# Cross-attention: heads in pairs on 64-row tiles, with maximum, reciprocal and normalisation once per pair

## What was changed

A pair of heads (2h, 2h+1) is now the unit. y is kept as high half (YH) and rest (YL) with one head in rows 0 to 63 and the other in rows 64 to 127, so a query product serves two heads at once. A score matmul uses 64 rows, one head's half, and the two heads' matmuls alternate, into two PSUM banks; high x high, high x rest and rest x high are done, and rest x rest falls away. Score buffers grow from two banks to four; the query and value products share one bank (psF) where they had three. The maximum, the reciprocal and the normalisation are each one instruction per pair. GpSimd splits x and the context (before: ScalarE the high half, VectorE the rest). The output copy is shared 4 to 4 (before: 5 by ScalarE, 3 by VectorE). Turning, copying and the value product come two slots later.

```diff
-    TURN, COPY, ADD = 3, 3, 7
-    Y_AT = (2, 3, 6, 7)
-    RS_ = 2
+    TURN, COPY, ADD = 5, 5, 9
+    Z_AT, Y_AT = (0, 2), (4, 6)
+    X_SPLIT, C_SPLIT = 0, 3
+    RS_ = 4
...
-    DV = (2, 4, 7)
+    DV = (0, 2, 4, 6)
...
             def slot(it, k, first, last):
                 q, hh = divmod(k, 8)
-                if k < 16:
-
-                    pe.wait_ge(y_ready, it * 8 + (4 * q + hh // 2 + 1))
+                if k < 16 and hh % 2 == 0:
+
+                    pe.wait_ge(c_split, it * 2 + (q + 1))
+                    pe.wait_ge(y_ready, it * 4 + (2 * q + hh // 4 + 1))
                     if not first or k >= RS_:
-                        pe.wait_ge(exp_done, it * 16 + (k - RS_ + 1))
+                        pe.wait_ge(exp_done, it * 16 + (k - RS_ + 2))
                     for ib in range(2):
-                        for n, c in enumerate((CHI, CLO)):
-                            mm = pe.matmul(psS[k % RS_][:, ib * NKEY:(ib + 1) * NKEY],
-                                           r(Y[:, q, hh, ib * P:(ib + 1) * P]), r(c[:, q, :]), start=n == 0, stop=n == 1)
+                        for n, (y, c) in enumerate(((YH, CHI), (YH, CLO), (YL, CHI))):
+                            for d in range(2):
+                                mm = pe.matmul(psS[(k + d) % RS_][:, ib * NKEY:(ib + 1) * NKEY],
+                                               r(rows(y, d)[:, q, hh // 2, ib * P:(ib + 1) * P]), r(rows(c, d)[:, q, :]),
+                                               start=n == 0, stop=n == 2)
                     mm.then_inc(sim_ready, 1)
-                    if hh in (0, 1):
-                        pe.wait_ge(y_ready, it * 8 + (4 * q + 2 + hh))
-                        for n, c in enumerate((CHI, CLO)):
-                            mm = pe.matmul(psY[hh][:, :], r(c[:, q, hh * P:(hh + 1) * P]), r(NS_[:, :]),
-                                           start=n == 0, stop=n == 1)
-                        mm.then_inc(z_psum, 1)
+                    if hh in Z_AT:
+                        z_piece(it, q, Z_AT.index(hh))
                     if hh in Y_AT and not (last and q == 1):
                         y_piece(it + q, 1 - q, Y_AT.index(hh), True)
...
+            def split_x(it, q, wait):
...
+                pool.tensor_tensor(r(XH[:, q, :]), XX[:, q, :], one[:, :].broadcast_to((P, NKEY)), ALU.mult).then_inc(split_own, 1)
+                pool.wait_ge(split_own, it * 4 + (2 * q + 1))
+                pool.tensor_tensor(r(XL[:, q, :]), XX[:, q, :], XH[:, q, :], ALU.subtract).then_inc(x_split, 1)
...
             def slot(it, k, first, last):
-                pool.wait_ge(ri_ready, it * 16 + (k + 1))
-                pool.tensor_tensor(E[:, k % RE, :, :], E[:, k % RE, :, :],
-                                   RI[:, k % RE, :].unsqueeze(2).broadcast_to((P, 2, NKEY)), ALU.mult).then_inc(norm_done, 1)
+                q, hh = divmod(k, 8)
+                if hh == X_SPLIT and not (last and q == 1):
+                    split_x(it + q, 1 - q, not (first and q == 0))
+                if hh == C_SPLIT and not (last and q == 1):
+                    split_c(it + q, 1 - q, not (first and q == 0))
+                if k % 2 == 0:
+                    pool.wait_ge(ri_ready, it * 8 + (k // 2 + 1))
+                    pair = E[:, k % RE:k % RE + 2, :, :]
+                    pool.tensor_tensor(pair, pair, RI[:, k % RE:k % RE + 2, :].unsqueeze(3).broadcast_to((P, 2, 2, NKEY)),
+                                       ALU.mult).then_inc(norm_done, 1)
...
-                    dve.wait_ge(sim_ready, it * 16 + (k + 1))
-                    dve.tensor_reduce(NM[:, k % RE, :], psS[k % RS_][:, :].rearrange("p (i j) -> p i j", i=2), AX.X,
-                                      ALU.max, negate=True).then_inc(max_ready, 1)
+                    if k % 2 == 0:
+                        dve.wait_ge(sim_ready, it * 8 + (k // 2 + 1))
+                        dve.tensor_reduce(NM[:, k % RE:k % RE + 2, :],
+                                          psS2[k % RS_ // 2][:, :, :].rearrange("p h (i j) -> p h i j", i=2), AX.X,
+                                          ALU.max, negate=True).then_inc(max_ready, 1)
...
-                t = k - 1
-                if (not first or t >= 0) and t < 16:
-                    dve.wait_ge(exp_done, it * 16 + (t + 1))
-                    dve.reciprocal(RI[:, t % RE, :], RS[:, t % RE, :]).then_inc(ri_ready, 1)
+                t = k - 2
+                if (not first or t >= 0) and t < 16 and t % 2 == 0:
+                    dve.wait_ge(exp_done, it * 16 + (t + 2))
+                    dve.reciprocal(RI[:, t % RE:t % RE + 2, :], RS[:, t % RE:t % RE + 2, :]).then_inc(ri_ready, 1)
```

More of the change, by code:

```diff
@@ L1098, in cross_attention @@
     r = lambda ap: ap.bitcast(F32R)
-    TURN, COPY, ADD = 3, 3, 7
-    Y_AT = (2, 3, 6, 7)
-    RS_ = 2
+    TURN, COPY, ADD = 5, 5, 9
+    Z_AT, Y_AT = (0, 2), (4, 6)
+    X_SPLIT, C_SPLIT = 0, 3
+    RS_ = 4
     RE, RA = 8, 8
+    PAIRS = HEADS // 2
     WQ = sb("WQ", [P, 4, HD])
@@ L1107, in cross_attention @@
     bout = sb("bout", [HD, 1])
+    one = sb("one", [P, 1])
+    one_ready = sem("one_ready")
     hi_m = sb("hi_m", [P, HEADS * HD])
-    MS = sb("MS", [P, HEADS, 2, HD])
+    MS = sb("MS", [P, HEADS * HD])
     NS_ = sb("NS_", [P, HEADS * HD])
@@ L1116, in cross_attention @@
     CLO = sb("CLO", [P, 2, NKEY])
-    Y = sb("Y", [P, 2, HEADS, NKEY])
+    YH = sb("YH", [P, 2, PAIRS, NKEY])
+    YL = sb("YL", [P, 2, PAIRS, NKEY])
     Z = sb("Z", [P, 2, 2, HEADS * HD])
@@ L1124, in cross_attention @@
     ps = lambda n, w=BW: ctx.enter_context(nc.psum_tensor(n, [P, w], F32))
-    psY = [ps("psY0"), ps("psY1"), ps("psY2")]
-    psS = [ps(f"psS{i}x") for i in range(RS_)]
+    psF = ps("psF")
+    psS2 = [ctx.enter_context(nc.psum_tensor(f"psS{i}x", [P, 2, BW], F32)) for i in range(RS_ // 2)]
+    psS = [psS2[i // 2][:, i % 2, :] for i in range(RS_)]
     psA = [ps("psA0"), ps("psA1")]
     psU = ps("psU", NKEY)
-    psM, psN = (psY[0], psS[1]), (psY[1], psY[2])
+    psM, psN = (psF, psS[1]), (psS[2], psS[3])
     w_in = sem("att_weights")
@@ L1136, in cross_attention @@
     c_in = [sem("ctx_rows0"), sem("ctx_rows1")]
-    hi_ready = sem("hi_ready")
-    lo_ready = sem("lo_ready")
+    split_own = sem("halves_own")
+    x_split = sem("x_halves_ready")
+    c_split = sem("ctx_halves_ready")
     y_psum = sem("y_in_psum")
@@ L1143, in cross_attention @@
     z_ready = sem("z_ready")
-    sim_ready = sem("scores_in_psum")
+    sim_ready = sem("score_pairs_in_psum")
     max_ready = sem("maxima_ready")
@@ L1154, in cross_attention @@
     out_part = sem("outputs_half_read")
-    DV = (2, 4, 7)
+    DV = (0, 2, 4, 6)
     by_dve = lambda hh: sum(1 for v in DV if v <= hh)
     ITER = NB // 2
-    LAST = 16 * ITER
     def at_wait(eng, it, k):
@@ L1195, in load @@
                 if wait:
-                    sp.wait_ge(lo_ready, it * 2 + (q - 1))
+                    sp.wait_ge(x_split, it * 2 + (q - 1))
+                    sp.wait_ge(c_split, it * 2 + (q - 1))
                 for half in range(2):
@@ L1226, in _ @@
             mm.then_inc(wprep_pe, 1)
-            pe.wait_ge(wprep, 14)
+            pe.wait_ge(wprep, 10)
             def y_piece(it, q, p, wait):
                 if p == 0:
[L1232 to L1240, removed]
+                    pe.wait_ge(x_split, it * 2 + (q + 1))
+                    if wait:
+                        pe.wait_ge(z_ready, it * 4 + 2 * q)
+                else:
+                    pe.wait_ge(y_ready, it * 4 + (2 * q + 1))
@@ L1241, in y_piece @@
                 for d in range(2):
                     for n, x in enumerate((XH, XL)):
-                        mm = pe.matmul(psY[(2 + p) % 3][:, d * NKEY:(d + 1) * NKEY],
-                                       r(MS[:, 2 * p + d, :, :].rearrange("p a c -> p (a c)")), r(x[:, q, :]),
-                                       start=n == 0, stop=n == 1)
+                        mm = pe.matmul(psF[:, d * NKEY:(d + 1) * NKEY], r(MS[:, (2 * p + d) * P:(2 * p + d + 1) * P]),
+                                       r(x[:, q, :]), start=n == 0, stop=n == 1)
@@ L1246, in y_piece, with z_piece @@
                 mm.then_inc(y_psum, 1)
+            def z_piece(it, q, jb):
+                if jb == 0:
+                    pe.wait_ge(y_ready, it * 4 + (2 * q + 2))
+                else:
+                    pe.wait_ge(z_ready, it * 4 + (2 * q + 1))
+                for n, c in enumerate((CHI, CLO)):
+                    mm = pe.matmul(psF[:, :], r(c[:, q, jb * P:(jb + 1) * P]), r(NS_[:, :]), start=n == 0, stop=n == 1)
+                mm.then_inc(z_psum, 1)
             def slot(it, k, first, last):
@@ L1255, in slot @@
                     for ib in range(2):
-                        for n, c in enumerate((CHI, CLO)):
-                            mm = pe.matmul(psS[k % RS_][:, ib * NKEY:(ib + 1) * NKEY],
-                                           r(Y[:, q, hh, ib * P:(ib + 1) * P]), r(c[:, q, :]), start=n == 0, stop=n == 1)
```

(92 more changed lines are left out.)

## The computation

```python
q = jnp.einsum('oc,bcn->bon', Wq, x)
kv = jnp.einsum('oc,bcm->bom', Wkv, context)
k, v = jnp.split(kv, 2, axis=1)
q, k, v = (split_heads(q), split_heads(k), split_heads(v))
sim = jnp.einsum('bhdi,bhdj->bhij', q, k)
attn = jax.nn.softmax(sim, axis=-1)
out = jnp.einsum('bhij,bhdj->bhid', attn, v)
out = jnp.transpose(out, (0, 1, 3, 2)).reshape(b, HIDDEN, -1)
return jnp.einsum('oc,bcn->bon', Wout, out) + bout[None, :, None]
```

## Baseline

| what | value |
|---|---|
| time, median of 3 runs | 1404.67 us (1404.22 to 1406.1) |
| profiled execution, its own time | 1406.58 us |
| its span in the profile | 1404.6 us |
| TensorE matmul busy | 1180.9 us (84%) |
| TensorE weight load busy | 929.9 us (66%) |
| VectorE busy | 888.0 us (63%) |
| ScalarE busy | 638.7 us (45%) |
| GpSimd busy | 546.3 us (39%) |

### One profiled run, no edit

How to read it: one execution, slowest core, us unless ns; L and a number is a source line. 1 busy time by engine, 2 the same in 40 slices (tenths; PEclk the granted TensorE clock), 3 DMA queues, 4 the chain that set the end, 5 groups by cost and what they waited for, 6 DMA issues and landing times. The chain is left out here.

```text
span 1404.6 us, 28554 instructions
## 1 busy us (share of the span) xinstructions
PE 1180.9 (84%) x9904; PEld 929.9 (66%) x9904; DVE 888.0 (63%) x1878; ACT 638.7 (45%) x1855; POOL 546.3 (39%) x691
## 2 busy tenths in 40 slices
PE   6993787888857389999999999999591999999994
PEld 3542565676634277777777777777491888888883
DVE  2386565445375688888888888888618444444445
ACT  1540111111010288888888888888521222222222
POOL 2135847465225045555555555555345500000000
PEclk9895565766557599999999999999855999999997
DMA  3000000000020300000000000000070000000001
GB/s 90 0 0 1 1 2 2 2 3 2 2 64 1 94 20 16 22 15 15 15 15 22 15 15 15 17 21 1 0 128 0 1 0 1 1 0 0 1 0 60
DMA packets 41675, 24.00 MB, mean 17 GB/s; under 512 B 22784, under 2 KB 41536, under 8 KB 41600
## 3 DMA queue, kind: packets, MB, share of 16 engines
q1 hardware_dynamic: 41600, 22.96, 6.4%
HBM read 16.66 MB, written 2.10 MB: 13 GB/s over the span
## 5 line engine op out<-in xcount | busy, mean ns | idle before, releaser
L1360 POOL TENSOR_TENSOR E<-E,RI 128x512 f32<-128x512 f32 x256 | 269.5, 1063 | 291.2 <-DVE RI L1410 286.7
L1275 PE MATMUL psA<-ident,E 128*128 128x128 f32 x1024 | 154.3, 273 | 0.2 <-POOL E L1360 0.2
L1861 DVE TENSOR_TENSOR HT<-SG,e 128x512 f32<-128x512 f32 (+1 forms) x68 | 46.7, 687 | 155.6 <-PE e L1775 147.4
L1289 PE MATMUL psU<-AT,Z 128*64 128x256 f32 x1024 | 138.6, 392 | 0.3 <-DVE x L1420 0.3
L1342 ACT ACTIVATE E<-psS0x,NM 128x256 f32<-128x256 f32 x256 | 119.3, 472 | 41.8 <-DVE NM L1401 41.8
L1828 ACT ACTIVATE SG<-e 128x512 f32<-128x512 f32 (+1 forms) x68 | 40.7, 598 | 214.5 <-PE e L1775 214.5
L1342 ACT ACTIVATE E<-psS1x,NM 128x256 f32<-128x256 f32 x256 | 120.3, 483 | 20.9 <-DVE NM L1401 17.5
L1275 PEld LDWEIGHTS psA<-ident,E 128*128 128x128 f32 x1024 | 120.9, 141 | 9.6 <-issue 0.8
L1791 PE MATMUL e<-down_parts,HH 128*128 128x256 f32 (+1 forms) x544 | 108.9, 283 | 0.7 <-DVE HL L1840 0.7
L1450 POOL MEMSET ln3eps<- 128x1 f32 x1 | 0.1, 99 | 276.7 <-POOLq L1750 276.7
L1401 DVE TENSOR_REDUCE NM<-psS0x 128x2 f32<-128x512 f32 x128 | 87.8, 686 | 28.4 <-PE psS0x L1257 27.4
(11 more groups left out here) (302 smaller groups left out, 2995.7 us busy)
## 6 DMA issues: line engine op xcount, KB each, us to landing
x_tok<-in_x_dram SPq DMA_DIRECT2D x2, 2048.0 KB, 8.3
XX<-x SPq DMA_DIRECT2D x64, 64.0 KB, 2.0
CC<-in_ctx_dram SPq DMA_DIRECT2D x64, 64.0 KB, 2.1
up_raw<-in_L_ffn_w_up_dram SPq DMA_DIRECT2D x8, 512.0 KB, 4.9
down<-in_L_ffn_w_down_dram SPq DMA_DIRECT2D x1, 2048.0 KB, 8.8
out_dram<-x SPq DMA_DIRECT2D x4, 512.0 KB, 4.2
nm_w<-in_L_attn_nm_w_dram SPq DMA_DIRECT2D x2, 128.0 KB, 4.7
WKV<-in_L_xattn_Wkv_dram SPq DMA_DIRECT2D x1, 256.0 KB, 3.2
```

The source lines that it names most:

```text
L1275: mm = pe.transpose(psA[t % 2][:, jb * NKEY + ib * P:jb * NKEY + (ib + 1) * P], E[:, t % RE, ib, jb * P:(jb + 1) * P], ident[:, :])
L1289: mm = pe.matmul(rows(psU, d)[:, :], Z[:, qa % 2, jb, h * HD:(h + 1) * HD], AT[:, (a + d) % RA, jb, :], start=ha == 0 and jb == 0, stop=ha ...
L1360: pool.tensor_tensor(E[:, k % RE, :, :], E[:, k % RE, :, :], RI[:, k % RE, :].unsqueeze(2).broadcast_to((P, 2, NKEY)), ALU.mult).then_inc( ...
L1861: dve.tensor_tensor(h, SG[0:rows(c), c % 2, :], bk[2 * (c % 2) + (c < NC)][0:rows(c), :], ALU.mult)\
```

## Measured

The edit cost 2.3% of the run time.

The kernel with the change takes 1437.34 us (median of 4 runs, 1436.91 to 1442.0). The kernel before took 1405.38 us over its 4 runs beside it. The ratio is 1.0234, with a 95% interval of 1.0209 to 1.0258, so the change makes the kernel slower by 32 us. Between the first and the last output of the attention (last line of VectorE's addition into x) lay 482.7 us before and 510.4 us after, so 28 of the 32 us are lost there.

A forecast was written before the change was run, and what follows sets the result against it. The prediction took TensorE to bound the kernel, with ScalarE close behind. A saving of 1.9 us per block over 32 blocks, 61 us, and a little more for exponential waits that go, gave 1342 us, range 1300 to 1395.

The forecast's parts named there:

- TensorE sets the pace: Attention stage: TensorE, busy 95.11 of 100 us, bounds the kernel, with ScalarE close behind at 87.84.
- should hide most of it: Shared PSUM bank: each product waits for the last one's copy; doubled score buffers and later turning mostly hide these longer hand-overs.
- TensorE's whole saving: TensorE, per attention block: 8 + 8 matmuls saved at 0.12 us, 1.9 us, taken as the net gain.
- the 64-row matmuls of two heads overlap: Score matmuls on TensorE: row halves of a head pair overlap, so 48 cost the time of 24.
- The strongest way to slower: Score matmuls: no overlap, 48 cost 48, TensorE does 8 x 0.12 us more per block, 1435 us; slower overall: chance 0.15.
- lost or gained work as forecast: Per block: ScalarE loses over 2 us, VectorE loses subtractions and splits but gains a copy, GpSimd reaches about 10.6 us.
- the maximum's fixed part: VectorE's maximum in attention: its fixed part is paid once per pair, counted as less work, no separate size given.
- the 61 us forecast: Whole attention stage: 32 blocks x 1.9 us of TensorE saving = 61 us net gain.

## Afterwards

### Why the prediction was wrong

Forecast were 1342 us, with 1300 to 1395; measured were 1437.34 us, slower by 2.3% where faster was forecast.

**The cause.** The change puts a chain through ScalarE and VectorE that holds one pair of heads at a time: the maximum of a pair (VectorE), the exponentials of its first head, the copy of a turned matrix and the copy of a query product (ScalarE), the subtraction of the query product and another copy of a turned matrix (VectorE), and only then the next maximum, in VectorE's fixed order. The trace has these starts one behind the other, 4.56 us per pair, in two of the four pairs of a block of 8 heads. TensorE needs about 3.46 us for a pair, as the one pair of a block that no such chain holds shows. With the query copy moved ahead of the exponentials, and nothing else changed, these two steps took 3.5 us and the kernel 1357.64 us, 3.1% under the kernel before (1407.01 us on that chip). Two other edits that only shorten the chain came within 6 us of the time that their terms ask for: taking both copies of turned matrices out of it gave steps of 3.47 and 3.74 us and 1375.97 us, doing the maximum per head gave steps of about 4.0 us and 1402.17 us.

A second, smaller chain holds the third pair of a block, 4.22 or 4.47 us by turns: after the maximum VectorE adds the finished outputs to x, TensorE's next value product waits for that, and the next scores stand behind it. In the kernel before, these waits were 0.3 us over the whole program, after the change 35.4 us. This is read from the traces; no run takes this chain away. With both chains a block takes 16.91 us where it took 15.92: 32 x 0.99 = 32 us, the measured loss.

**What bounds the kernel.** Said was that TensorE sets the pace, 95 of 100 us busy, and that a cut in its work is a gain in time. That fits the kernel before. After the change TensorE was busy 83 of 100 us: the bound went to chains in which no engine is full. The sum went by the busy time of each engine and did not lay the new order of two engines side by side.

**Hand-overs.** The prediction saw that products through one shared PSUM bank wait for each other, said that doubled score buffers and later turning "should hide most of it", and took TensorE's whole saving as the net gain. This is the step that failed. The hand-overs were not hidden: over TensorE's 3.46 us per pair they cost 2 x 1.1 us in the first chain and about 0.9 us in the second, 3.1 us per block, more than the 1.9 us forecast. And the wait on the bank was not the costly one: making the products 0.5 us later cut TensorE's waits for the bank from 19.6 to 5.7 us in 200 us, and the kernel took 1442.66 us. The costly hand-over is the query copy's place behind the exponentials and the subtraction's place ahead of the next maximum. More score buffers would not have helped there, as far as the trace shows: the next pair's scores lay ready at about 807.0 us, and VectorE began on them at 808.46 us.

**TensorE's saving.** Said was that the 64-row matmuls of two heads overlap, which would save 1.9 us per block, and the overlap was right: two start every 0.12 us, where single ones did before. The size was too high. By its busy share TensorE's work on a block fell by about 1.1 us, from 15.14 (95.11% of 15.92) to 14.05 us (83.11% of 16.91). The sum left out that the products of 128 rows start about 0.2 us late behind each group of 64-row matmuls, four times per block. The strongest way to slower was named as no overlap, at 1435 us. The time came out near that for another reason; the agreement is chance.

**ScalarE, VectorE and GpSimd.** All lost or gained work as forecast (ScalarE from 88 to 69 of 100 us, VectorE from 86 to 59, GpSimd from 53 to 60). That the maximum's fixed part is paid once per pair was counted as a gain. It was a cost: it saves VectorE about 0.07 us per pair (1.22 us against 1.29 for two maxima in a row), and makes the first head's exponentials wait about 0.53 us longer in the chain. Doing the maximum once per head again was worth 35 us.

**The size.** With the query copy moved, a block took 14.80 us, which is 32 x (15.92 - 14.80) = 36 us of gain in the attention, of the 61 us forecast; that is about what TensorE's saving of 1.1 us per block gives. The kernel's time fell by 49 us (1407.01 to 1357.64) because, in the profiled execution, some 13 us more lay behind the attention, in stages that the edit leaves alone: TensorE's granted clock averaged 0.75 and 0.81 in the first two stretches of 50 us there, against 0.56 and 0.69 before the change, between its levels of 1.2 and 2.4 GHz. The second chain was still there, with steps of 4.21 and 4.46 us; it would be worth some 28 us (32 x 0.88), an estimate that no run tests.

### What to carry to other kernels

When a change makes work coarser or moves it between engines, the sum of each engine's work is only a lower bound: write the new order of each engine down, and follow one unit from an instruction back to the same instruction of the next unit; the length of that loop is the pace if it exceeds every engine's work. A sign in a trace is two engines that wait for each other by turns while all of them have room. Then look for an instruction whose input has long been ready and which stands behind a wait, or one that stands ahead of work whose input is ready, and move it; here moving one copy by one slot took 61 us out of the attention.

### What the runs showed of the hardware

The normalisation of a pair (128x1024) took GpSimd 1.893 us, less than twice the 1.065 us of one head (128x512), and the splits of 128x256 took it 0.61 us (product with one) and 0.73 us (difference).

Going from 64-row score matmuls to products of 128 rows costs TensorE a little. In the trace after, the last score pair starts at 812.58 us, the next product at 812.79 and the one after it at 813.13: 0.21 and 0.34 us apart. In the trace before, behind score matmuls of 128 rows, the same products start 0.12 and 0.23 us apart (812.17, 812.29, 812.52). So about 0.2 us go at each such place. The page of the Trainium skill "TensorEngine Tiling (Array Packing)", section Key Properties, says that a change of the tiling mode drains TensorE; the 0.2 us fit that, and no run here singles it out.
